# Closer bursts of the first tokens' output projection, and evenly spread transposes, in the last attention unit

## The diff under test

`OP_AT` and `TURN_AT` now count halves of a key tile (two heads' scores) instead of whole key tiles. The first two bursts stay behind key tiles 14 and 15 of the unit before. The other ten, which stood behind key tiles 0 to 9 of the last unit, now stand behind its halves 0, 1, 2, 4, 5, 6, 8, 9, 10 and 12, that is three in two key tiles, the last one in the middle of key tile 6. The transposes stood behind key tiles 13 (one group), 14 (one) and 15 (two), and now stand behind 12, 13, 14 and 15, one group each.

```diff
-        OP_AT = {(NU - 1, KT - 2 + n) if n < 2 else (NU, n - 2): divmod(n, len(SPLIT)) for n in range(TT * len(SPLIT))}
-        TURN_AT = {(NU, KT - 3): (0,), (NU, KT - 2): (1,), (NU, KT - 1): (2, 3)}
+        OP_AT = {(NU - 1, 2 * (KT - 2 + n) + 1) if n < 2 else (NU, (n - 2) * 4 // 3): divmod(n, len(SPLIT))
+                 for n in range(TT * len(SPLIT))}
+        TURN_AT = {(NU, 2 * (KT - FT + f) + 1): f for f in range(FT)}
...
-                def first_tokens(unit, kt):
-
-                    if (unit, kt) in OP_AT:
-                        first_project(*OP_AT[unit, kt])
-                    for f in TURN_AT.get((unit, kt), ()):
-                        first_turn(f)
+                def first_tokens(unit, half):
+
+                    if (unit, half) in OP_AT:
+                        first_project(*OP_AT[unit, half])
+                    if (unit, half) in TURN_AT:
+                        first_turn(TURN_AT[unit, half])
...
-                            if n % GH == GH - 1:
-                                first_tokens(unit, 2 * j + n // GH)
+                            if n % 2:
+                                first_tokens(unit, 4 * j + n // 2)
```

## What the kernel has to compute

```python
h = _ada_norm(x, cond, ln1_g, ln1_b, ada1_w, ada1_b)
q, k, v = split_heads(h @ wq + bq), ...            # q and k with rotary embedding
attn = softmax(q k^T / sqrt(32), masked)
x = x + (attn v) @ wo + bo                         # the output projection
h = _ada_norm(x, cond, ln2_g, ln2_b, ada2_w, ada2_b)
return x + gelu(h @ ff_w1 + ff_b1) @ ff_w2 + ff_b2
```

## Baseline

| | us |
|---|---|
| median of 3 runs | 2756.82 |
| lowest, highest | 2753.99, 2757.5 |
| the profiled execution's own time | 2753.67 |
| its span | 2751.9 |
| PE busy | 2652.5 (96%) |
| DVE busy | 1827.2 (66%) |
| ACT busy | 1631.5 (59%) |
| POOL busy | 1748.5 (64%) |

### One profiled run, no edit

One profiled execution on the slowest core, in us unless ns is written; L12 is line 12 of the kernel. 1 busy time (PEld: TensorE's weight loads), 2 busy tenths in 40 slices (PEclk: granted clock), 3 DMA queues, 4 the chain that ended last, 5 costly groups with the idle time before them and its releaser, 6 DMA issues. The chain is left out here.

```text
span 2751.9 us, 64864 instructions
## 1 busy us (share of the span) xinstructions
PE 2652.5 (96%) x27344; PEld 1199.8 (44%) x27344; DVE 1827.2 (66%) x3073; ACT 1631.5 (59%) x2593; POOL 1748.5 (64%) x903
## 2 busy tenths in 40 slices
PE   5989969999999999999999999999799999999999
PEld 4444414544444444444444344444244444444444
DVE  6778558888888888888888888888432233223221
ACT  2334306888888888888888888888533123213312
POOL 1666716998999999899999989999722102210210
PEclk9999968999999999999999999999999999999999
DMA  6556330111101111111101111110011101101100
GB/s 227 184 178 193 120 80 25 39 32 37 43 29 39 34 30 41 37 35 37 35 29 39 32 37 43 29 51 12 16 34 47 46 1 47 46 10 37 46 16 16
DMA packets 117498, 145.25 MB, mean 53 GB/s; under 512 B 20910, under 2 KB 82734, under 8 KB 116182
## 3 DMA queue, kind: packets, MB, share of 16 engines
q1 hardware_dynamic: 116344, 140.31, 16.1%
q10 hardware_dynamic: 868, 0.86, 0.1%
HBM read 98.11 MB, written 42.75 MB: 51 GB/s over the span
## 5 line engine op out<-in xcount | busy, mean ns | idle before, releaser
L1190 ACT ACTIVATE probs<-st_ps,sc 128x512 f32<-128x512 f32 x2048 | 1267.0, 686 | 302.9 <-PE st_ps L1381 297.9
L1217 DVE TENSOR_REDUCE block_max<-max_ps 128x1 f32<-128x512 f32 x2048 | 1292.9, 684 | 227.7 <-PE max_ps L1307 220.1
L1111 POOL TENSOR_TENSOR psum<-probs 128x1024 f32<-128x1024 f32 x448 | 1057.0, 2388 | 186.6 <-PE l_ps L1409 186.6
L1601 PE MATMUL y_ps<-w,gh 128*128 128x512 f16 x1536 | 334.0, 379 | 0.0
L1123 POOL TENSOR_TENSOR psum<-psum,probs 128x1024 f32<-128x1024 f32 x128 | 301.1, 2390 | 0.0
L1661 DVE SCALAR_TENSOR_TENSOR gh<-gf,sc,gh 128x512 f16<-128x512 f32 x128 | 104.2, 819 | 257.7 <-ACT gh L1704 257.7
L1396 PE MATMUL o_ps<-probs,vst 128*32 128x512 f32 x2064 | 269.6, 592 | 0.0
L1396 PE MATMUL o_ps<-probs,values_or_outputs 128*32 128x512 f32 x2048 | 268.6, 592 | 0.0
L1307 PE MATMUL max_ps<-keys_or_tokens,queries_or_h 97*32 97x512 f16 x2048 | 220.0, 416 | 24.1 <-DMA keys_or_tokens<-mask_add 23.6
L1409 PE MATMUL l_ps<-psum,ones 128*32 128x512 f32 x1808 | 237.6, 594 | 2.3 <-POOL psum L1111 2.3
L1685 ACT ACTIVATE gf<-u_ps,b,sc 128x512 f32<-128x512 f32 x128 | 99.5, 777 | 232.5 <-PE u_ps L1591 208.0
(11 more groups left out here) (149 smaller groups left out, 2758.5 us busy)
## 6 DMA issues: line engine op xcount, KB each, us to landing
raw<-in_L_cond_ff_w SPq DMA_DIRECT2D x16, 1024.0 KB, 8.4
inv_sum<-inverses SPq DMA_DIRECT2D x132, 64.0 KB, 2.0
xs<-in_x SPq DMA_DIRECT2D x8, 1024.0 KB, 10.7
v<-vt SPq DMA_DIRECT2D x8, 1024.0 KB, 5.9
keys_or_tokens<-in_x SPq DMA_DIRECT2D x8, 1024.0 KB, 8.0
out<-keys_or_tokens SPq DMA_DIRECT2D x7, 1024.0 KB, 4.2
o_hi<-ohl SPq DMA_DIRECT2D x33, 128.0 KB, 1.9
o_lo<-ohl SPq DMA_DIRECT2D x33, 128.0 KB, 1.9
```

The lines of the kernel that those rows point to most:

```text
L1111: pool.tensor_tensor(psum2[:, slot_of(u, j), heads, :], probs[:, k % NSLOT, heads, :], probs[:, (k + 1) % NSLOT, heads, :], ALU.add).then_ ...
L1190: act.activation(probs[:, kt % NSLOT, hd, :], st_ps[:, n % RING, :], ACT.Exp, scale=keep["sc"][:, C_ALPHA:C_ALPHA + 1]).then_inc(probs_rea ...
L1217: dve.reduce_max(block_max[:, par, j // NQ, j % NQ:j % NQ + 1], max_ps[:, slot, :], AX.X).then_inc(max_used, 1)
L1601: mm = pe.matmul(y_ps[:, t % 2, :], gh[:, gp, m, t * P:(t + 1) * P], keep["w2"][:, wp, m, :], start=n == 0 and m == 0, stop=n == 2 and m = ...
```

## Forecast, written ahead of the run

GpSimd's unbroken additions, not the projection, were taken to hold VectorE and so the path to the feed-forward stage. Later bursts 2.7 us plus one key tile 2.5 us make 5.2 us more: 2762 us, between 2750 and 2766.

## Measured

The kernel needs nearly the same time, 0.15% more.

In 20 runs each the changed kernel took 2760.34 us (median; 2756.9 to 2763.74) and the kernel before 2755.72 us (2753.99 to 2758.05). The ratio is 1.0015, 95% interval 1.0009 to 1.0022: slower by some 4 us (2.5 to 6.1). The profiled execution of after has a span of 2761.1 us against 2751.9 us, 9.2 us more. Of the 9.2 us, 3.1 us lie ahead of the change, in identical instructions.

The account below looks back on a forecast made before the run.

Parts of the forecast that it names:

- the layer norm's first small step (L115) come at about 1948: Last attention unit, behind the projection: VectorE's 128x4 step would come at about 1948, inside GpSimd's same run, and wait.
- three more bursts in the first three pairs: Last unit's first three pairs: nine bursts instead of six, 3 x 0.9 = 2.7 us later; normalised tokens at 1972.3.
- one more key tile behind the wait: First transposes, one key tile earlier: scores of one more key tile lie behind their wait, about 2.5 us.
- the feed-forward stage unchanged: Stage after the last attention unit: itself unchanged, with the 5.2 us falling on GpSimd's path to it.
- The sum: Path through GpSimd to the feed-forward stage: 2.7 + 2.5 = 5.2 us.
- The strongest way to the other side: GpSimd pauses once, L115 slips through, the 7.66 us wait vanishes: about 2751 us; faster by over 0.2% given 0.20.
- the two terms for the wait and the key tile: Last unit: 2.7 us for GpSimd's later run and tokens, 2.5 us for one more key tile's scores behind the wait.

## Review

### Why the prediction was right, and which terms were off

The main cause of the slowdown: the change moves the wait of TensorE, it does not shorten it. The first transposes wait for VectorE's layer norm, and VectorE's small steps on SBUF tiles are held by GpSimd's unbroken additions. So the layer norm ends shortly after GpSimd's run, and not when the projection lets it. With GpSimd's additions of two pairs cut to 32 of 512 columns, VectorE's steps fell from 2.3 to 0.24 us, TensorE's wait from 9.60 to 1.89 us, and the kernel from a ratio to before of 1.0015 to 0.9980. With the bursts crowded, the wait ends 1.55 us later; with the transposes one key tile earlier, about 2.0 us more work stands behind it. A lower granted clock makes up the rest.

The mark is GpSimd's multiply for the unit before, an instruction just ahead of the change; starts are compared by their distance from it.

- The prediction had the layer norm's first small step (L115) come at about 1948 and wait inside GpSimd's run. Right: with the 3.09 us taken off that this execution was already late at the mark, it came at 1949.1 (1952.23). The projection ended 7.4 us earlier, yet the transposes began 1.55 us later. With only the last four bursts brought forward, so that the projection ended 4.3 us earlier and the first three pairs were not crowded, the transposes began 1.2 us earlier, and the kernel took 0.9995 of before (0.9986 to 1.0004).
- It had three more bursts in the first three pairs start GpSimd's run 2.7 us later, and the normalised tokens come 2.7 us later. Its own two rows are 0.97 us apart, not 0.9, which makes 2.9 us. The run started 3.2 us and ended 3.14 us later, but the transposes, which follow the tokens, began only 1.55 us later: for the tokens this term was mis-sized. The prediction took it that nothing of VectorE's chain gets done inside the run, as before, when its first step stood 8.79 us. Here one step got in at each of GpSimd's additions, and only three of its twelve steps and the normalising were left when GpSimd stopped: 2.74 us from there to the transposes (1971.55 to 1974.29), against 4.33 us before. With the bursts alone moved the kernel took 1.0005 of before (0.9996 to 1.0014), by the timeline 1.4 us more.
- It had one more key tile behind the wait cost 2.5 us. With the transposes alone moved, 2.45 us more lay between the first transposes and GpSimd's low halves, its last work of the attention stage (17.91 against 15.46 us), and the kernel took 1.0011 of before (1.0002 to 1.0020). But 0.4 of these 2.45 us is clock, as the table below shows: the work itself is 2.0 to 2.1 us, so this term was somewhat too large. (By the prediction's own rows, 6.5 us less two bursts of 0.97 us are 2.3 us for each key tile.)
- It had the feed-forward stage unchanged, and no term for the clock anywhere. The stage's work is unchanged, but its first 20 us were granted 0.85 of the full clock instead of 0.92, and it took 1.3 us longer in the profiled run. This term was missing.

TensorE's granted clock explains what is left. Behind waits of TensorE of 5.48 to 10.28 us it stood at 0.50, the lower of its two levels (1.2 GHz), for 3.5 to 6.4 us before it rose to 1.00 (2.4 GHz); only with the short additions, where the wait was 1.89 us, it was still at 1.00 for 1.3 us and fell then. Two windows behind the wait of the kernel before, then three of the changed kernel (same columns: window, length, PE, PEld, DVE, ACT, POOL, granted clock, DMA share, GB/s):

```profile
1969.60:1974.10 4.50, 4.45 (x32) 1.85 (x36) 0.81 (x1) 1.00 (x2) 1.36 (x1) 0.58 0.01 4
1974.10:1979.00 4.90, 4.90 (x56) 2.13 (x48) 1.96 (x3) 4.90 (x10) 3.35 (x2) 1.00 0.08 27
```

```profile
1974.30:1978.80 4.50, 4.50 (x28) 1.52 (x28) 0.81 (x1) 1.50 (x3) 0.00 (x0) 0.50 0.01 4
1978.80:1981.20 2.40, 2.40 (x20) 1.07 (x20) 0.81 (x1) 1.03 (x2) 0.00 (x0) 0.61 0.00 0
1981.20:1987.20 6.00, 6.00 (x72) 2.33 (x68) 1.62 (x2) 5.60 (x10) 4.70 (x2) 1.00 0.07 22
```

The table reads the clock in windows of 0.25 us over the 14 us behind each start; "lost" is the sum of the window lengths times what the clock lacked of 1.00.

| in us | first transposes to low halves | lost | rest | first feed-forward matmul to the end | lost | rest |
|---|---|---|---|---|---|---|
| before | 15.46 | 1.88 | 13.58 | 761.17 | 1.58 | 759.59 |
| bursts alone moved | 15.32 | 1.74 | 13.58 | 761.05 | 1.50 | 759.54 |
| last four bursts earlier | 16.12 | 2.55 | 13.57 | 761.49 | 1.93 | 759.56 |
| transposes alone moved | 17.91 | 2.26 | 15.65 | 762.01 | 2.44 | 759.57 |
| changed kernel | 18.73 | 3.19 | 15.54 | 762.49 | 2.98 | 759.51 |
| changed, two pairs' additions short | 17.34 | 1.71 | 15.63 | 762.43 | 2.84 | 759.59 |

The rests agree within 0.01 us where the transposes stand as before, within 0.11 us where they stand one key tile earlier, and within 0.08 us in the feed-forward stage. So in this pair of profiled executions the change cost 1.55 us by the later end of the wait, 2.0 us by the key tile, and 1.3 and 1.4 us by the clock behind the wait and in the feed-forward stage, together 6.2 us against the 6.1 us measured. The clock's part is not the change's alone: with only the last four bursts earlier, in a kernel that was no slower, 0.7 us more than before were lost behind the wait. In the feed-forward stage the three kernels with the transposes moved lost 2.4 to 3.0 us and the three others 1.5 to 1.9 us; with one profiled execution each, that is a hint and not shown.

- The sum was 5.2 us, and the 20 timed runs give 4.6 us by medians (2.5 to 6.1 by the ratio). That it came so near is in part luck: the two terms for the wait and the key tile were together 1.7 us too large (5.2 against 3.5 measured), and the clock, which the sum left out, made up for part of that.
- The strongest way to the other side had VectorE slip through one pause of GpSimd, the wait vanish and the kernel come out at 2751 us. It was a true mechanism in small. VectorE slipped through step by step without a pause, but at 2.3 us for each of a dozen steps the chain does not come out ahead of GpSimd's end.

The Trainium skill, page "SBUF — State Buffer", section "Who interferes with whom", states that VectorE and GpSimd share one pair of SBUF ports under an exclusive lock, which a VectorE instruction takes in its 2-port mode or with two SBUF inputs, and that other forms do not contend. This case's traces agree on which forms were held: L115, a TENSOR_SCALAR from SBUF to SBUF, stood 8.79 us, while BATCH_NORM_STATS2 kept its 0.68 us and the last residual (L1255), with one of its two inputs in PSUM, its 0.75 us beside additions of the same run. No run here isolates the ports themselves. The same section has the lock held for one instruction; here it stayed with GpSimd over several (see the last section), and the measurement decides.

On the clock, the page "TensorE: Matmul & The Clock Gate" of the Trainium skill, section "What's actually happening", has two levels only, set by TensorE's recent activity. The trace agrees: in the stretches of the table every window of 0.25 us shows 0.50 or 1.00, save the one at each change from one to the other.

### What to carry to other kernels

Before pulling work forward, follow what releases its consumer: here the wait belonged to a short VectorE instruction that showed 8.79 us instead of the 0.17 us of its twins, beside an unbroken run of GpSimd. An instruction that is many times longer than its twins elsewhere is a wait that no idle column shows. And on an engine that runs strictly in order, a consumer placed earlier than its data only moves more of that engine's work behind the wait; place it by when the data come. Last, before a remainder of a microsecond is given to the change, work out what the granted clock took in the same stretch: here that left rests which agree within 0.11 us wherever the work was the same.

### What the runs showed of the hardware that I had not expected

How VectorE's instructions get past GpSimd's run differs by case. The layer norm's first small step (L115) was held over the rest of the run before (8.79 us) and with the transposes alone moved (8.75 us), past four starts of GpSimd instructions. In the changed kernel, with the bursts alone moved, with only the last four bursts earlier, and with the short additions, one VectorE step came through about every 2.3 us, one for each addition. A third form is the bias add of 128x512 (L1263 before, L1264 after), whose longest of four lasted 15.55 us in both. In the kernel before and with the transposes alone moved, the first small step came in the middle of the pairs' additions, in the other four kernels during the group additions ahead of them; what decides between the two ways was not tried. GpSimd's additions hardly suffered from it: four of them took 9.26 us with VectorE's steps between, and 9.37 us before.
